# Last stage of a two-layer decoder: the weighted sums of five tiles moved to TensorE, tile by tile

**Trace summary.** One profiled execution on the slowest core, in us unless ns is written; L12 is line 12 of the kernel. 1 busy time (PEld: TensorE's weight loads), 2 busy tenths in 40 slices (PEclk: granted clock), 3 DMA queues, 4 the chain that ended last, 5 costly groups with the idle time before them and its releaser, 6 DMA issues. The chain is left out here.

```text
span 929.6 us, 18265 instructions
## 1 busy us (share of the span) xinstructions
PE 768.7 (83%) x6887; PEld 470.8 (51%) x6887; DVE 478.0 (51%) x1239; ACT 304.3 (33%) x703; POOL 213.0 (23%) x267
## 2 busy tenths in 40 slices
PE   4599988777839996999999999869969999999900
PEld 4467765555514443555556666647734444444400
DVE  6745665666326883445545444425943333333337
ACT  0012333444221000133333333323335555555500
POOL 3200121111000001000000000023436666666510
PEclk9999998999658995699999999977989999999965
DMA  9492000000020000000000000019312222222263
GB/s 302 125 291 67 2 3 2 2 3 2 1 91 0 1 0 1 1 1 1 2 2 1 2 1 2 1 46 257 118 40 86 86 86 86 86 87 88 71 218 116
DMA packets 48123, 55.28 MB, mean 59 GB/s; under 512 B 7366, under 2 KB 43174, under 8 KB 47334
## 3 DMA queue, kind: packets, MB, share of 16 engines
q1 hardware_dynamic: 38246, 34.11, 12.4%
q0 software_dynamic: 6656, 16.85, 5.4%
q10 hardware_dynamic: 3136, 3.15, 1.0%
HBM read 41.45 MB, written 12.65 MB: 58 GB/s over the span
## 5 line engine op out<-in xcount | busy, mean ns | idle before, releaser
L609 DVE TENSOR_REDUCE nmf<-bank 128x4 f32<-128x512 f32 x192 | 123.7, 686 | 138.8 <-PE bank L295 138.6
L495 ACT ACTIVATE pt<-bank 128x512 f32<-128x512 f32 x192 | 104.2, 595 | 252.3 <-PE bank L315 252.3
L295 PE MATMUL bank<-kk,qT 32*128 32x256 f32 x768 | 115.5, 419 | 15.2 <-ACT pt L495 8.3
L726 POOL TENSOR_TENSOR rstd<-vare,half 128x1 f32<-128x1 f32 x32 | 17.7, 552 | 438.8 <-DVE vare L670 438.8
L295 PEld LDWEIGHTS bank<-kk,qT 32*128 32x128 f32 x768 | 70.7, 194 | 53.6 <-issue 36.8
L1464 PE MATMUL bank<-wgu,g_xgT 128*64 x256 | 90.6, 477 | 0.0
L1464 PE MATMUL bank<-g_wgu,g_xgT 128*64 128x352 f32 x256 | 90.6, 477 | 0.0
L315 PE MATMUL bank<-nm,sel 32*128 32x128 f32 x768 | 86.4, 343 | 0.0
L307 PE MATMUL bank<-qT,kk 32*128 32x512 f32 x256 | 78.0, 687 | 1.7 <-ACT pt L495 1.4
L1429 POOL DMA_INDIRECT out_rows<-g_og,g_out_row x64 | 63.4, 990 | 58.1 <-DVE g_og L1533 54.9
L1484 PE MATMUL bank<-wd,g_hT 128*64 x256 | 68.9, 392 | 0.1
(11 more groups left out here) (243 smaller groups left out, 1370.5 us busy)
## 6 DMA issues: line engine op xcount, KB each, us to landing
wgu<-in_L_ffn_w_gate SPq DMA_DIRECT2D x4, 1408.0 KB
wgu<-in_L_ffn_w_up SPq DMA_DIRECT2D x4, 1408.0 KB
wd<-in_L_ffn_w_down SPq DMA_DIRECT2D x32, 176.0 KB
g_y<-out_rows SPq DMA_DIRECT2D x4, 768.0 KB, 16.6
g_y<-out_rows ACTq DMA_DIRECT2D x4, 768.0 KB, 17.2
sparse_table<-f_m_re SPq DMA_DIRECT2D x2, 1024.0 KB
f_m_re<-sparse_table SPq DMA_DIRECT2D x2, 1024.0 KB
f_idx_row<-in_L_ffn_mask_idx SPq DMA_DIRECT2D x1, 1024.0 KB
```

Of the source, the lines that this page charges most:

```text
L295: return pe.matmul(bank, q, k, start=first, stop=r == 1, skip_group_check=True)
L495: act.activation(T.pt[2 * (t % 2) + u][:, :], STB[u][:, :], ACT.Exp, scale=own[v].scale).then_inc(exp_done, 1)
L609: dve.tensor_reduce(T.nmf[v % 2][:, 2 * (c % 2) + u, at:at + 4], SB[u][:, :].rearrange("p (h k) -> p h k", h=4), AX.X, ALU.max, negate=Tru ...
```

**Old kernel.**

| What | us |
|---|---|
| median of 3 runs | 929.71 |
| lowest, highest | 925.07, 933.79 |
| the profiled execution's own time | 931.42 |
| its span (first to last instruction) | 929.6 |
| mean granted TensorE clock in it | 0.914 |

**Computes.**

```
scores  = sigmoid(x @ gate_w)                        # 32 experts
...                                                  # two of four groups barred, then top 6
weights = weights / sum(weights, -1)                 # 6 weights per row
d       = each of the 6 experts' outputs for the row
expert_out = sum(d * weights[..., None], axis=1)     # per row: 6 weighted rows of 256
shared     = silu(x @ sw_gate) * (x @ sw_up) @ sw_down
x = layernorm(x + expert_out + shared)               # (x - mean) / sqrt(var + 1e-5)
```

**Patch.**

`combine` gets the PSUM banks as an argument and a new plan. All 16 loads go out on SP, half a tile (three choices, 384 KB) each, with a semaphore each. Tiles 1, 2, 4, 5 and 7 are summed by TensorE in PSUM bank t: first the identity times x_all, then for each choice a diagonal matrix of that choice's weights times y. ScalarE makes the 30 diagonal matrices as copies of the identity with a scale per partition. Tiles 0, 3 and 6 stay on VectorE. Statistics, aggregate, epsilon, power (GpSimd) and norm are done per tile, the statistics and norms of TensorE's tiles reading PSUM, in an order that is written out by hand for VectorE. G.diag is placed behind G.y in the memory that the experts' weights have left. The stage has 32 semaphores instead of 12.

```diff
-def combine(nc, T, G, out):
+def combine(nc, T, G, out, banks):
+    ON_PE = (1, 2, 4, 5, 7)
...
+        loaded = [[sem(f"loaded{t}_{h}") for h in range(2)] for t in range(B)]
+        sums = [sem(f"sums{t}") for t in range(B)]
...
+        half = TOP // 2
+        def total(t):
+            return banks[t][:, 0:D] if t in ON_PE else T.x_all[:, t, :]
+        @block.sync
+        def _(sp):
+            for t in range(B):
+                for h in range(2):
+                    these = slice(h * half, (h + 1) * half)
+                    sp.dma_start(G.y[:, t, these, :], entries[t][:, these, :]).then_inc(loaded[t][h], 16)
+            for t in range(B):
+                sp.wait_ge(normed, t + 1)
+                sp.dma_start(out[t, :, :], T.x_all[:, t, :]).then_inc(stored, 16)
+            sp.wait_ge(stored, 16 * B)
         @block.scalar
         def _(act):
-            for t in range(1, B, 2):
-                act.dma_start(G.y[:, t, :, :], entries[t]).then_inc(loaded[t], 16)
+            for i, t in enumerate(ON_PE):
+                for k in range(TOP):
+                    act.activation(G.diag[:, i, k, :], T.ident[:], ACT.Copy, scale=G.w[:, t, k:k + 1]).then_inc(diag_ready, 1)
+        @block.tensor
+        def _(pe):
+            for t in ON_PE:
+                pe.matmul(total(t), T.ident[:], T.x_all[:, t, :], start=True, stop=False, skip_group_check=True)
+            for i, t in enumerate(ON_PE):
+                for k in range(TOP):
+                    if k % half == 0:
+                        pe.wait_ge(diag_ready, i * TOP + k + half)
+                        pe.wait_ge(loaded[t][k // half], 16)
+                    last = pe.matmul(total(t), G.diag[:, i, k, :], G.y[:, t, k, :], start=False, stop=k == TOP - 1, skip_group_check=True)
+                last.then_inc(summed, 1)
         @block.gpsimd
         def _(pool):
-            pool.wait_ge(res, sums + B + 1)
-            pool.tensor_tensor(G.rstd[:], G.vare[:], T.half[:, 0:1].broadcast_to([128, B]), ALU.pow).then_inc(rstd_done, 1)
+            for t in range(B):
+                pool.wait_ge(var_done, t + 1)
+                pool.tensor_tensor(G.rstd[:, t:t + 1], G.vare[:, t:t + 1], T.half[:], ALU.pow).then_inc(rstd_done, 1)
...
+            def add(t, k):
+                if k % half == 0:
+                    dve.wait_ge(loaded[t][k // half], 16)
+                if k:
+                    dve.wait_ge(sums[t], k)
+                dve.scalar_tensor_tensor(T.x_all[:, t, :], G.y[:, t, k, :], G.w[:, t, k:k + 1], T.x_all[:, t, :], ALU.mult, ALU.add).then_inc(sums[t], 1)
...
+            for k in range(TOP):
+                add(0, k)
+            add(3, 0)
+            stats(0)
+            add(3, 1)
+            aggregate(0)
+            add(3, 2)
+            variance(0)
+            stats(1)
+            add(3, 3)
+            aggregate(1)
+            norm(0)
...
+            variance(3)
+            add(6, 0)
+            stats(4)
+            add(6, 1)
+            aggregate(4)
+            norm(3)
+            add(6, 2)
+            variance(4)
+            stats(5)
+            add(6, 3)
+            aggregate(5)
+            norm(4)
+            add(6, 4)
+            variance(5)
+            add(6, 5)
+            norm(5)
+            stats(6)
+            aggregate(6)
+            variance(6)
+            stats(7)
+            norm(6)
+            aggregate(7)
+            variance(7)
+            norm(7)
...
-        G.y = Memory(nc, end - weights, end)("g_y", [128, B, TOP, D])
+        last = Memory(nc, end - weights, end)
+        G.y, G.diag = last("g_y", [128, B, TOP, D]), last("g_diag", [128, 5, TOP, 128])
...
-            combine(nc, T, G, out)
+            combine(nc, T, G, out, banks)
```

More of the change, by code:

```diff
@@ L1543, in _ @@
             in_order(step)
-def combine(nc, T, G, out):
+def combine(nc, T, G, out, banks):
+    ON_PE = (1, 2, 4, 5, 7)
     with Stage(nc, "c") as stage, ExitStack() as ctx:
         sem = stage.sem
-        loaded = [sem(f"loaded{t}") for t in range(B)]
-        res = sem("res")
+        loaded = [[sem(f"loaded{t}_{h}") for h in range(2)] for t in range(B)]
+        sums = [sem(f"sums{t}") for t in range(B)]
+        diag_ready = sem("diag_ready")
+        summed = sem("summed")
         stat = sem("stat")
+        aggr = sem("aggr")
+        var_done = sem("var_done")
@@ L1554, in combine @@
         rstd_done = sem("rstd_done")
+        normed = sem("normed")
         stored = sem("stored")
         block = ctx.enter_context(nc.Block())
-        sums = TOP * B
         entries = G.out_rows[0:TOP * B * S, :].rearrange("(k t p) c -> t p k c", t=B, p=128)
+        half = TOP // 2
[11 more added lines that the diff above has]
+            sp.wait_ge(stored, 16 * B)
@@ L1565, in _ @@
         @block.gpsimd
         def _(pool):
-            pool.wait_ge(res, sums + B + 1)
-            pool.tensor_tensor(G.rstd[:], G.vare[:], T.half[:, 0:1].broadcast_to([128, B]), ALU.pow).then_inc(rstd_done, 1)
[L1570 to L1573, removed]
             for t in range(B):
-                sp.wait_ge(res, sums + B + 1 + t + 1)
-                sp.dma_start(out[t, :, :], T.x_all[:, t, :]).then_inc(stored, 16)
-            sp.wait_ge(stored, 16 * B)
+                pool.wait_ge(var_done, t + 1)
@@ L1579, in _ @@
+                pool.tensor_tensor(G.rstd[:, t:t + 1], G.vare[:, t:t + 1], T.half[:], ALU.pow).then_inc(rstd_done, 1)
         @block.vector
         def _(dve):
[L1582 to L1596, removed]
-                dve.wait_ge(stat, t + 1)
[L1598 to L1604, removed]
+            def add(t, k):
[4 more added lines that the diff above has]
+                dve.scalar_tensor_tensor(T.x_all[:, t, :], G.y[:, t, k, :], G.w[:, t, k:k + 1], T.x_all[:, t, :], ALU.mult, ALU.add).then_inc(sums[t], 1)
@@ new lines, in stats, with aggregate, variance @@
+            def stats(t):
+                if t in ON_PE:
+                    dve.wait_ge(summed, ON_PE.index(t) + 1)
+                else:
+                    dve.wait_ge(sums[t], TOP)
+                dve.bn_stats(G.stats[:, t, :], total(t)).then_inc(stat, 1)
+            def aggregate(t):
+                dve.wait_ge(stat, t + 1)
+                dve.bn_aggr(G.mv[:, t, :], G.stats[:, t, :]).then_inc(aggr, 1)
+            def variance(t):
+                dve.wait_ge(aggr, t + 1)
+                dve.tensor_scalar(G.vare[:, t:t + 1], G.mv[:, t, 1:2], EPS, None, ALU.add).then_inc(var_done, 1)
@@ new lines, in norm @@
+            def norm(t):
+                dve.wait_ge(rstd_done, t + 1)
+                dve.tensor_scalar(T.x_all[:, t, :], total(t), G.mv[:, t, 0:1], G.rstd[:, t:t + 1],
+                                  ALU.subtract, ALU.mult).then_inc(normed, 1)
+            for k in range(TOP):
[8 more added lines that the diff above has]
+            add(3, 3)
@@ new lines, in _ @@
+            aggregate(1)
+            norm(0)
+            add(3, 4)
+            variance(1)
+            stats(2)
+            add(3, 5)
+            aggregate(2)
+            norm(1)
+            variance(2)
+            stats(3)
+            aggregate(3)
+            norm(2)
+            variance(3)
[8 more added lines that the diff above has]
+            add(6, 3)
```

**After the run.** Faster: a run takes 1.0% less time than it did.

The changed kernel takes 920.19 us (median of 9 runs, 914.66 to 924.51) against 929.37 us before (9 runs, 923.92 to 933.79): a ratio of 0.9897, 95% interval 0.9863 to 0.993, and 9.2 us less between the medians. 919.6 us was forecast. The profiled execution has a span of 918.4 us, for 929.6.

What follows compares the result with a forecast made beforehand. VectorE, adding until 13.4 us after the last load, was taken to bound the last stage. Last norm at 916.75, store and end gave 919.5 against 929.6; 10.1 off the 929.71 median forecast 919.6 us, range 916 to 926.5.

Steps and rivals of the forecast that it cites:

- The bound: Last stage: VectorE is busy until 925.75 us, 13.4 us after the last loaded byte; that stretch can be won from.
- sign of error: Last stage: the prediction is wrong if the stage still ends more than 13 us after its last load.
- The other sign of error: Ahead of the last stage: the prediction is wrong if anything before 891 us moved.
- The sum: Last stage: tile 7's store issued at 916.8 us, plus 1.8 to land and 0.9 to end: 919.5 against 929.6.
- I take the same total rate: Last stage's loads: sixteen halves on SP land 1.2 us apart, the last still at 912.3 us.
- from about 895: TensorE in the last stage: granted clock at 1.00 from about 895 us in most windows.
- Rival 1: Last stage: TensorE stays at clock 0.50 and becomes the bound, 927.4 us; chance 0.14.
- the clock at 0.50 for tile 7: TensorE's last tile: sums at 915.1 us instead of 913.8, 0.9 after VectorE asks; total 920.5 us.
- Rival 2: Last stage's loads: one queue feeds halves less well than two, 1.4 us per half, about 922.3 us; chance 0.12.
- Rival 3: Last stage's loads: SP's queue falls to 207 GB/s, 1.9 us per half, 930 us; chance 0.04.
- Rival 4: Last stage's loads gain as well, no straggler and shorter gaps: 917 us; chance 0.04.
- Costs taken as nothing: Last stage: ScalarE's diagonals (8.5 us) hidden; semaphore clearing 0; PSUM reads some 0.01 us each, ignored.

Runs made afterwards that it cites:

- e1: Changed kernel with all eight tiles summed on VectorE, none on TensorE; ratio to before 0.9931 (0.9896 to 0.9966), stage 35.63 us.
- e2: Changed kernel with one GpSimd power over eight tiles, all norms behind it; ratio to before 0.9953 (0.9916 to 0.999), stage 33.59 us.
- e8: The changed kernel run again unchanged; ratio to before 0.9887 (0.9841 to 0.9933), stage 29.21 us.
- e10: The changed kernel once more, unchanged, beside e9 on the same chip; ratio to before 0.9866 (0.9812 to 0.992), stage 29.93 us.
- e3: Changed kernel with second halves of tiles loaded on ScalarE's queue, first halves on SP; ratio to before 0.985 (0.980 to 0.9901), stage 30.24 us.
- e6: Changed kernel with eight whole-tile loads of 768 KB on SP in place of sixteen halves; stage 29.49 us.
- e7: Changed kernel with tile 6 also on TensorE, loads alternating on two queues, tiles 6 and 7 loaded by choice; ratio to before 0.9917, stage 29.06 us.
- e9: Loads of e7, but TensorE sums tiles 1, 2, 3, 4, 6, 7 and VectorE 0 and 5; ratio to before 0.9887, stage 28.23 us.
- e5: e3 plus unused identity matmuls on TensorE, three ahead of tile 4 and four ahead of tile 7; stage 28.91 us.
- e4: Changed kernel with each of the 30 diagonal matmuls done twice, first into a bank nobody reads; stage 40.32 us.

**Why the prediction was right.**

**The bound.** Right: VectorE's 13.4 us behind the last byte were what could be won. After, the last norm ends 26.39 - 21.76 = 4.6 us behind it, and the stage 29.14 - 21.76 = 7.4, less than the 13 that were to be a sign of error. e1 and e2 show that both means were needed. The other sign of error, that something before 891 us moved, came without one: the stage began at 889.27 for 891.45, but in e8 and e10, the same kernel, at 898.71 and 893.82. It was no fit sign.

**The sum.** Forecast for the stage: 919.5 - 891.45 = 28.05 us; measured 29.14, 1.1 us more. By the steps of the sum, counted from the first issue of each:

| step | forecast | measured |
|---|---|---|
| add(6,0) starts (tile 6's first half) | 17.25 | 17.89 |
| statistics of tile 6 | 21.95 | 23.01 |
| norm(6) done | 23.85 | 24.91 |
| last norm done | 25.30 | 26.39 |
| end | 28.05 | 29.14 |

Two terms were mis-sized. The loads: 0.64 us at add(6,0), 0.9 at the last landing. "I take the same total rate" held but for the two us of the dip, which e3 and e6 do not have. And VectorE's stretch from add(6,0) to the statistics of tile 6, costed 4.7 us, took 5.12. 0.14 us of the difference is the wait of norm(5) for tile 5's power, 0.44 us for 0.3: that power took 0.79 us (911.00) where the others took 0.55. Another 0.23 are norm(4) and norm(5), which read PSUM: from the start of each to the next instruction's it is 0.43 us (909.95 to 910.38) and 0.46 (911.82 to 912.28), for 0.33 costed. The rest fits: 3.38 us from the statistics of tile 6 to the last norm's end for 3.35, and 2.75 us from the last norm's end to the end of the span, both times.

**The median.** It came within 0.6 us, closer than the stage did, and that is in part luck: 10.1 us were to be gained from 929.71, 9.2 were gained from 929.37. The 9.2 us between the medians (6.5 to 12.7 by the ratio's interval) and the stage's 9.0 agree.

**TensorE.** A matmul at 1.00 was costed 0.43 us within a run. 5.42 us for twelve are 0.45, right. When the clock rises was wrong: "from about 895", behind the five identity matmuls, would be 3.6 us into the stage; it was 9.35, during the first tile's sums. It cost nothing, since TensorE had slack then (6.95 us for tiles 1 and 2 where 5.42 would do, and still done 0.24 us before tile 4's first half was there). So the pause between tiles 2 and 4, forecast at about 2 us, was 0.24; the one ahead of tile 7 was 1.97. Tile 7's sums came at 23.64 instead of 22.35, hidden just so by VectorE's queue.

**Rival 1** (clock at 0.50 throughout) did not come, but its mechanism is real: in e10 the same kernel lost 0.8 us of the stage to it, near the 0.9 that the prediction gave for "the clock at 0.50 for tile 7", and e3 lost 0.88 us of waiting to it. The Trainium skill ("TensorE: Matmul & The Clock Gate", section "HAM oscillation — how this bites in real kernels") tells of a kernel in which each tile's matmuls are shorter than the wait for the next load, and in which every tile starts at the lower clock. Ahead of tile 7 the pauses here are shorter than the tile's matmuls, 1.97 us against 2.83, and the traces show both: in the changed kernel the pause of 1.97 us went once without a fall and once with one, and that of 2.26 us in e3 with one.

**Rival 2** (halves feed less well) came in small: not 1.4 us per half throughout, but one dip. **Rival 3** did not: the rate is 351 GB/s from 896 to 909, and it came near 207 GB/s in one us only. **Rival 4** did not.

**Costs taken as nothing.** ScalarE's diagonals took 8.87 us for 8.5 costed and were hidden. The semaphores' clearing is not seen in the 2.75 us tail. The norm out of PSUM was costed 0.01 us over SBUF; it takes 0.54 for 0.41. One of them stands in the chain's end, 0.13 us; two more stand in the stretch ahead of it, with the 0.23 us above.

**What stays open.** Why sixteen halves on one queue dip and eight whole tiles don't: e3 and e6 each remove the dip, and nothing here tells the number of transfers from their size. What decides, in equal runs, whether the clock falls ahead of tile 7; the longer pause ahead of tile 4 in e10 and e3 (1.52 and 1.35 us, for 0.24 in the first profile and none in e8) goes with the fall, but no run varied it alone. And how the 2.5 us of e1 part between the half loads and the finish.

**What to carry to other kernels.**

When the last stage is one engine working off what has long been loaded, look first at which part of its work can be closed per tile and which can go to an idle engine: here the one (with loads in halves) brought 2.5 us, the other 4.5, and both together 9.0. Right before the end, give the idle engine no more tiles in a row than it can do at the pace of the loads: at 2.65 us a tile against 2.25 per landing, four in a row as the last ones were too many (e7), and the same number of tiles with a gap ahead of the last two (e9) ended 0.8 us earlier, by one profile of each. A gain of a us in a stage is read from its own trace, and from more than one, since the same kernel's stage varied by 0.8 us; in a whole of 920 us, whose earlier stages move by several us, no number of runs used here showed it.

**What the runs showed of the hardware that I had not expected.**

- Sixteen transfers of 384 KB on one queue lost rate 3 to 6 us after the first issue, down to 209 GB/s; eight of 768 KB on the same queue, or the halves on two queues, kept 353 to 385. Single packets were slow in the dip: of those that began in these three us the median took 0.046 us in every run, but the longest 0.92 to 1.71 us in the six profiles with sixteen halves on one queue, and at most 0.28 in e3, e5, e6, e7 and e9.
- The clock rose 4.4 to 12.3 us into the stage in equal or nearly equal kernels, in e2, e4 and e6 fell back once before it stayed, and for one kernel with the same pause of 1.97 us fell in one execution and not in another. It fell behind all four pauses of TensorE of 2.26 to 3.34 us and behind none up to 1.69 us.
- A norm with two per-partition scalars takes 0.54 us when it reads 128x256 from PSUM and 0.41 from SBUF, while the statistics take 0.42 and 0.43 from either.
- GpSimd's power of 128x1 took 0.55 to 0.57 us in seven of eight cases in the changed kernel and 0.79 in one. That one is no chance: tile 5's power, and it alone, took 0.78 in e3, e5, e6, e8 and e10 too, which have the same order on VectorE; in e1, with another order, all eight took 0.55 to 0.57. Why is open.
